# Dealing the side work of a graph-convolution and attention kernel to other slots of its step, and fetching the first half of x in slot 10 of the step before

## The chip, the core and the metric

One core of a Trainium2 chip runs the whole program. The metric is the device time of one execution in microseconds (us). TensorE (PE) does the matrix products, VectorE (DVE), ScalarE (ACT) and GpSimd (POOL) the elementwise work, and SyncE (SP) issues every DMA. SBUF is the working memory; PSUM, eight banks of 128 x 512 float32, is what PE writes. Each engine takes its own instructions in the order of the program and waits on semaphores for the others.

## The reference

The input x has 16 batches of 512 rows by 256 features, and one 512 x 512 graph `adj` is shared by all. Cut to what matters:

```python
deg_inv_sqrt = where(deg > 0, rsqrt(deg), 0)                    # deg = adj.sum(axis=1)
norm_adj = adj * deg_inv_sqrt[:, None] * deg_inv_sqrt[None, :]
y = layernorm(x + norm_adj @ (x @ weight) + bias)               # per batch
q, k, v = split(y @ w_qkv)                                      # 8 heads of 32
a = softmax(where(adj == 0, -inf, q @ k.T / sqrt(32)))
o = (a @ v) @ w_proj + b_proj
out = layernorm(y + o + layernorm(o) * ln_gamma + ln_beta)
```

## The kernel before

**Steps and slots.** The batches go through a software pipeline. Every engine runs `step(i)` for i from -2 to 17, and each step has 16 slots (`s` from 0 to 15). Step i does the scores of batch i. Beside them lies side work of its neighbours: of `first` = i + 2 the graph convolution, of `front` = i + 1 the transposition of y and q, k and v, of `last` = i - 1 the rest of the attention, and of `back` = i - 2 the output projection and the two last layernorms. What `s` an `if` names sets the order of the work; no scheduler moves anything.

**What stands in every slot.** PE computes two tiles of transposed scores (`score_t`, L464 and L467: first the mask through an identity, then q and k), then two tiles of plain scores (`score`, L444), and in odd slots one round of P times V (`weigh`, L480, 8 matmuls). DVE masks each plain tile and takes its row maximum (`mask_and_max`, L772), ACT takes exponentials of it (L593) and of the transposed tiles (L585). The plain scores of slot s wait for the row maxima of slot s - 1 (two PSUM banks), and the second transposed tile for ACT's exponential of slot s - 1 (three banks). So DVE and ACT can be about one slot late before PE stands still. In slots 2 and 10 there is one more link: `c_row_copy` (L762) copies a small tile of softmax constants out of a score bank, and the second score of that slot waits for it.

**The side work** shares two PSUM banks, `misc_bank(0)` and `misc_bank(1)`. A user fills its bank on PE, ACT copies the high part out (`yt_hi`, `stage_hi`, `z_hi`, `v`), DVE computes the low part (`yt_lo`, `stage_lo`, `z_lo`) or adds (`r_add` L705, `o_add` L715), and then the next user may write. Products are split into high and low parts, three matmuls for each product.

**Names that the argument uses.** `split_x` (L692, L694) makes the high and low part of x in four pieces; `ln1_finish` (L794 to L815) normalises y; `ln2_stats`, `ln2_rstd`, `ln2_add` (L835, L840), `ln3_stats` and `ln3_finish` (L853) are the last layernorms; `c_column` (L748 to L753) makes the softmax constants. On POOL, `add_bias` (L931) adds the bias to x, `add_o` (L939) adds o, and `add_beta` (L949) follows each half of `ln2_add`. SP moves q and k of a head group into `q_stack` and `k_stack` with three DMAs each (`load_stack`, L277), the constants with two (`load_c`, L262), x in two halves (`load_x`, L254) through one buffer `x_raw`, and the output (L284).

## Time and profile before

| | |
|---|---|
| times of three runs | 952.54, 954.25, 958.52 us; median 954.25 us |
| profiled execution: its time, its span | 956.08 us, 954.3 us |
| mean granted TensorE clock | 0.973 |
| busy: PE, DVE, ACT, POOL | 873.3, 785.0, 754.7, 139.4 us |

The span runs from the first to the last instruction; 1.8 us of the execution lie around it. In a timeline row, the first number is the start from the beginning of the span, the second the time from there to the end of the group, and brackets tell how long the engine had been idle and who released it. A pipelined engine's next instruction starts before the one ahead has ended, so costs are read from start to start. In the windows of a middle step the clock column is 1.00.

### The profile page before, as it was taken

How to read it: one execution, taken by the hardware profiler on the slowest of the kernel's cores; microseconds unless marked ns; L12 is line 12 of the kernel's file. 1: busy time of each engine (PE TensorE's matmuls, PEld its weight loads, DVE VectorE, ACT ScalarE, POOL GpSimd, SP SyncE). 2: the span in 40 equal slices, each digit the busy share in tenths (PEclk: the TensorE clock that was granted, in tenths of full speed). 3: DMA queues.
4: the chain of work that ended last, by engine and by line, in shares of the span. 5: the costliest groups of instructions: out<-in, count | busy, mean ns of one | idle time of the engine just before them, and what ended most of it. 6: DMA issues, size and time to landing. Idle time of an engine off the chain costs nothing.

```text
span 954.3 us, 15520 instructions
## 1 busy us (share of the span) xinstructions
PE 873.3 (92%) x4656; PEld 539.9 (57%) x4656; DVE 785.0 (82%) x2384; ACT 754.7 (79%) x1875; POOL 139.4 (15%) x115
## 2 busy tenths in 40 slices
PE   4667999999999999999999999999999999989792
PEld 4555656565565656565565656556565656545341
DVE  7566777889898988889898888989888898877855
ACT  4145888888888888888888888888888888899970
POOL 6201010112111110212111111211211021111111
PEclk8788999999999999999999999999999999999997
DMA  4287455462645655263555636164565626264001
GB/s 143 50 109 97 67 79 78 66 80 61 86 80 68 101 78 91 53 85 64 79 90 79 100 58 86 55 87 86 68 100 74 83 58 86 48 89 67 2 24 44
DMA packets 48866, 71.51 MB, mean 75 GB/s; under 512 B 5008, under 2 KB 23440, under 8 KB 48784
## 3 DMA queue, kind: packets, MB, share of 16 engines
q1 hardware_dynamic: 48784, 70.54, 48.0%
q8 instruction: 37, 0.61, 0.3%
q14 instruction: 45, 0.37, 0.2%
HBM read 11.27 MB, written 8.39 MB: 21 GB/s over the span
## 4 chain that ended last, share of the span: by engine, by line
PE 73%; DVE 13%; DMA 4%; ACT 4%; issue 4%; POOL 1%; SPq 1%; DVEq 0%; POOLq 0%
PE ps L313 24%; PE ps L480 11%; PE ps L464 10%; PE ps L467 10%; PE ps L444 10%; PE ps L339 8%; DVE neg_s L772 4%; DVE y L815 2%; ACT neg_s L593 2%; DVE stats L779 2%; DMA k_stack<-stage_lo 1%; DVE yt_lo L719 1%; ACT pt L585 1%; DMA q_stack<-c_rows 1%; DMA beta<-in_L_gnn_ln_beta 1%
## 5 line engine op out<-in xcount | busy, mean ns | idle before, releaser
L593 ACT ACTIVATE neg_s<-neg_s,neg_max 128x512 f32<-128x512 f32 x512 | 368.7, 722 | 66.3 <-DVE neg_max L772 64.8
L772 DVE CUSTOM_DVE_ANT_0 neg_s<-ps,negmask 128x512 f32<-128x512 f32 x512 | 332.5, 686 | 64.0 <-PE ps L444 34.9
L585 ACT ACTIVATE pt<-ps 128x512 f32<-128x512 f32 x512 | 274.1, 590 | 16.9 <-PE ps L467 16.7
L467 PE MATMUL ps<-q_stack,k_stack 98*128 98x512 f32 x512 | 268.9, 583 | 3.3 <-DMA q_stack<-c_rows 3.1
L464 PE MATMUL ps<-negmask_t,ident_b 128*128 128x512 bf16 x512 | 199.4, 389 | 7.2 <-ACT pt L585 7.2
L444 PE MATMUL ps<-k_stack,q_stack 96*128 96x512 f32 x512 | 173.1, 413 | 8.8 <-DVE neg_max L772 5.9
L480 PE MATMUL ps<-pt,v 128*32 128x512 f32 x1024 | 136.2, 604 | 0.0
L444 PEld LDWEIGHTS ps<-k_stack,q_stack 96*128 96x128 f32 x512 | 98.3, 193 | 45.0 <-DVE neg_max L772 17.2
L464 PEld LDWEIGHTS ps<-negmask_t,ident_b 128*128 128x128 bf16 x512 | 49.4, 96 | 118.6 <-issue 86.1
L467 PEld LDWEIGHTS ps<-q_stack,k_stack 98*128 98x128 f32 x512 | 102.6, 200 | 4.4 <-DMA q_stack<-c_rows 3.9
L931 POOL TENSOR_TENSOR xb<-x_raw,bias_g 128x512 f32<-128x512 f32 x31 | 39.9, 1288 | 438.0 <-DMA x_raw<-in_x 438.0
L593 ACT ACTIVATION_READ_ACCUMULATOR neg_s<-neg_s,neg_max 128x1 f32 x512 | 100.5, 196 | 0.0
L734 DVE SCALAR_TENSOR_TENSOR stage_lo<-ps,stage_hi 128x512 fp32r<-128x512 f32 x64 | 44.1, 690 | 42.4 <-ACT stage_hi L564 42.4
L949 POOL TENSOR_TENSOR yb<-y,beta 128x512 f32<-128x512 f32 x32 | 41.4, 1295 | 244.6 <-DVE o L840 244.6
L564 ACT ACTIVATE stage_hi<-ps 128x512 fp32r<-128x512 f32 x64 | 38.1, 596 | 37.7 <-PE ps L313 37.5
L339 PE MATMUL ps<-at_hi,x_hi 128*128 128x512 f32 x128 | 54.6, 427 | 4.8 <-DVE at_lo L660 4.8
L939 POOL TENSOR_TENSOR yb<-yb,o 128x512 f32<-128x512 f32 x32 | 41.0, 1281 | 112.2 <-DVE o L715 112.1
L313 PE MATMUL ps<-yt_hi,wq_hi 128*128 128x512 f32 x128 | 55.1, 431 | 1.4 <-DVE yt_lo L719 1.4
L313 PE MATMUL ps<-yt_lo,wq_hi 128*128 128x512 f32 x128 | 51.8, 404 | 0.0
L339 PE MATMUL ps<-at_lo,x_hi 128*128 128x512 f32 x128 | 51.8, 404 | 0.0
L313 PE MATMUL ps<-yt_hi,wq_lo 128*128 128x512 f32 x128 | 51.5, 403 | 0.0
L339 PE MATMUL ps<-at_hi,x_lo 128*128 128x512 f32 x128 | 51.5, 402 | 0.0
(94 smaller groups left out, 1401.1 us busy)
## 6 DMA issues: line engine op xcount, KB each, us to landing
q_stack<-stage_hi SPq DMA_DIRECT2D x64, 256.0 KB, 5.9
k_stack<-stage_hi SPq DMA_DIRECT2D x64, 256.0 KB, 8.2
q_stack<-stage_lo SPq DMA_DIRECT2D x32, 256.0 KB, 5.6
k_stack<-stage_lo SPq DMA_DIRECT2D x32, 256.0 KB, 9.8
out<-o SPq DMA_DIRECT2D x16, 512.0 KB, 3.2
x_raw<-in_x SPq DMA_DIRECT2D x31, 256.0 KB, 3.4
pt<-in_adj SPq DMA_DIRECT2D x2, 512.0 KB, 4.1
q_stack<-c_rows SPq DMA_DIRECT2D x64, 8.0 KB, 1.9
```

The costliest lines, as they stand in the source:

```text
L313: last = nc.tensor.matmul(dst, a, b, start=n == 0, stop=n == len(terms) - 1)
L339: last = nc.tensor.matmul(ps[:, misc_bank(c), :], p, q, start=half == 0 and n == 0, stop=half == 1 and n == len(terms) - 1)
L444: nc.tensor.matmul(ps[:, SA + turn % 2, :], q_stack[parity(b)][0:KS, g * J + j, t * P:(t + 1) * P], k_stack[parity(b)][0:KS, g * J + j, :] ...
L464: nc.tensor.matmul(ps[:, bank, :], ident_b[:, :], negmask_t[:, m, :], start=True, stop=False)
L467: nc.tensor.matmul(ps[:, bank, :], k_stack[parity(b)][0:KC, h, m * P:(m + 1) * P], q_stack[parity(b)][0:KC, h, :], start=False, stop=True) ...
L480: last = nc.tensor.matmul(ps[j * HD:(j + 1) * HD, AV, :], v[:, parity(b), m, h * HD:(h + 1) * HD], pt[:, u % PT_RING, j % 2, :], start=m = ...
L585: nc.scalar.activation(pt[:, u % PT_RING, n, :], ps[:, st_bank(u, n)[0], :], ACT.Exp).then_inc(p_exp, 1)
L593: nc.scalar.activation(neg_s[:, k % MS_RING, :], neg_s[:, k % MS_RING, :], ACT.Exp, bias=neg_max[:, parity(b), col], scale=-1.0, accum_out ...
L734: nc.vector.scalar_tensor_tensor(stage_lo[:, which, :], ps[:, misc_bank(2 * g + which), :], (SCALE, 1.0)[which], stage_hi[:, which, :].bit ...
L772: nc.vector.tensor_tensor_reduce(out=neg_s[:, k % MS_RING, :], in0=ps[:, SA + (k if k < 4 else k + 1 if k < 20 else k + 2) % 2, :], in1=ne ...
L939: nc.gpsimd.tensor_tensor(yb[:, parity(b), tiles, :], yb[:, parity(b), tiles, :], o[:, tiles, :], ALU.add).then_inc(yo_set, 1)
L949: nc.gpsimd.tensor_tensor(yb[:, parity(b), tiles, :], y[:, parity(b), tiles, :], beta[:, :].unsqueeze(1).to_broadcast([P, 2, D]), ALU.add) ...
```

## The change

The tensors, the arithmetic and what every slot holds by itself stay as they are. What changes is the slot of the side work (s of the step; w marks the odd slots, which hold a `weigh` too):

| slot | PE's side work before | PE's side work now |
|---|---|---|
| 0 | second half of v (batch i) | first half of v (batch i) |
| 1 w | first half of the projection | second half of v |
| 2 | none | first half of the projection |
| 3 w | both transpositions of y | second half of the projection |
| 4 | second half of the projection | both transpositions of y |
| 5 w | q, group 0 | none |
| 6 | k, group 0 | q, group 0 |
| 7 w | aggregation | k, group 0 |
| 8, 9 w, 10 | aggregation | aggregation |
| 11 w | q, group 1 | aggregation |
| 12 | k, group 1 | q, group 1 |
| 13 w, 14 | GCN product | GCN product |
| 15 w | first half of v (batch i + 1) | k, group 1 |

ACT's and DVE's parts follow a slot later. On DVE `ln2_stats` goes from slots 3 and 5 to 4 and 6, the second `ln2_add` from slot 10 to 9, `ln3_stats` from 13 to 11, `ln3_finish` from 15 to 13, `z_lo` from 9 and 11 to 10 and 12, the second `o_add` from 5 to 4, the first from 2 to 3. `ln1_finish` stays in slot 2, `c_column` and `c_row_copy` stay in 9, 10, 1 and 2. The GCN product swaps its two banks. In step -1 the GCN product and v were in slots 11 to 14; now v of batch 0 stands in step 0. On SP, k of group 1 is loaded at the next step's start, and the first half of x in slot 10 of the step before, behind the constants.

```diff
@@ SP @@
             def step(i):
-                if not first_step(i):
-                    load_x(minus(i, -2), 0)
+                if i != 0:
+                    load_stack(i, 1, 1)
...
                 load_c(i, 0)
+                load_x(minus(i, -3), 0)
                 if not filling(i):
                     load_stack(minus(i, -1), 1, 0)
-                    load_stack(minus(i, -1), 1, 1)
                 store(minus(i, 2))
@@ PE, waits @@
-                    if c == 1:
-                        wait(pe, v_set, upto(2, minus(b, 1), 2))
-                        pe.wait_ge(y_set, upto(T, b, T))
-                    else:
-                        wait(pe, o_set, upto(2, minus(b, 3), 1))
+                    wait(pe, v_set, upto(2, minus(b, 1), c + 1))
+                    wait(pe, o_set, upto(2, minus(b, 3), c + 1))
+                    pe.wait_ge(y_set, upto(T, b, T))
...
-                    else:
-                        wait(pe, o_set, upto(2, minus(b, 1), 2))
-                        pe.wait_ge(v_set, clipped(2, minus(b, -2), 2))
-                        pe.wait_ge(yt_lo_set, clipped(C, minus(b, -3), 1))
+                    wait(pe, o_set, upto(2, minus(b, 1), h + 1))
+                    pe.wait_ge(v_set, clipped(2, minus(b, -2), h + 1))
@@ PE, slots @@
-                    if s == 0 and i != 0:
-                        values(i, 1)
...
-                    if s in (1, 4):
-                        project(back, s // 4)
-                    if s == 3:
+                    if s in (0, 1):
+                        values(i, s)
+                    if s in (2, 3):
+                        if i == 0:
+                            queries_keys(0, 1, s - 2)
+                        project(back, s - 2)
+                    if s == 4:
+                        transpose_y(front, 0)
                         transpose_y(front, 1)
-                        transpose_y(front, 0)
-                    if s in (5, 6):
-                        queries_keys(front, 0, s - 5)
...
+                    if s in (6, 7):
+                        queries_keys(front, 0, s - 6)
@@ DVE, slots @@
-                    if s in (3, 5):
-                        ln2_stats(back, s // 4)
+                    if s in (4, 6):
+                        ln2_stats(back, s // 6)
                     if s == 7:
                         ln2_rstd(back)
-                    if s in (8, 10):
-                        ln2_add(back, s // 2 - 4)
+                    if s in (8, 9):
+                        ln2_add(back, s - 8)
+                    if s == 11:
+                        ln3_stats(back)
                     if s == 13:
-                        ln3_stats(back)
-                    if s == 15:
                         ln3_finish(back)
```

**Order on PE.** Before, slots 3 and 4 of a middle step, from the plain scores of slot 3 on (`ps<-ident,y` is the transposition, `ps<-wp_hi,ot_hi` the projection):

```order
L444 MATMUL ps<-k_stack,q_stack 128x512 [waits row_max] x2
L480 MATMUL ps<-pt,v 32x512 [waits p_exp]
L480 MATMUL ps<-pt,v 32x512 x3
L369 MATMUL ps<-ident,y 128x128 [waits y_set,v_set]
L369 MATMUL ps<-ident,y 128x128 x3
L369 MATMUL ps<-ident,y 128x128 [waits o_set]
L369 MATMUL ps<-ident,y 128x128 x3
L464 MATMUL ps<-negmask_t,ident_b 128x512 [waits p_exp]
L467 MATMUL ps<-q_stack,k_stack 128x512 [waits c_loaded1]
L464 MATMUL ps<-negmask_t,ident_b 128x512 [waits p_exp]
L467 MATMUL ps<-q_stack,k_stack 128x512
L444 MATMUL ps<-k_stack,q_stack 128x512 [waits row_max] x2
```

The next row there is the projection, which waits for `yt_lo_set`. Now, slots 4 and 5, from the plain scores of slot 4 on (the line numbers are those of the changed kernel):

```order
L438 MATMUL ps<-k_stack,q_stack 128x512 [waits row_max] x2
L368 MATMUL ps<-ident,y 128x128 [waits y_set,o_set,v_set]
L368 MATMUL ps<-ident,y 128x128 x3
L368 MATMUL ps<-ident,y 128x128 [waits y_set,o_set,v_set]
L368 MATMUL ps<-ident,y 128x128 x3
L458 MATMUL ps<-negmask_t,ident_b 128x512 [waits p_exp]
L461 MATMUL ps<-q_stack,k_stack 128x512
L458 MATMUL ps<-negmask_t,ident_b 128x512 [waits p_exp]
L461 MATMUL ps<-q_stack,k_stack 128x512
L438 MATMUL ps<-k_stack,q_stack 128x512 [waits row_max] x2
L474 MATMUL ps<-pt,v 32x512 [waits p_exp]
L474 MATMUL ps<-pt,v 32x512 x3
```

The transpositions stand a slot later, and behind them come only the tiles of slots 5 and 6 until q waits for `yt_lo_set`.

**Order on DVE.** Before, from `c_column` in slot 9 to `c_row_copy` in slot 10:

```order
L748 TENSOR_TENSOR c_col<-neg_max,ln_sums 128x16
L751 CAST c_parts<-c_col 128x16
L753 TENSOR_TENSOR c_parts<-c_col,c_parts 128x16
L772 ISA neg_s,neg_max<-ps,negmask 128x512
L772 ISA neg_max 128x1
L772 ISA neg_s,neg_max<-ps,negmask 128x512
L772 ISA neg_max 128x1
L719 TENSOR_TENSOR z_lo<-ps,z_hi 128x512
L762 CAST c_rows<-ps 32x128
```

Now, the same stretch:

```order
L735 TENSOR_TENSOR c_col<-neg_max,ln_sums 128x16
L738 CAST c_parts<-c_col 128x16
L740 TENSOR_TENSOR c_parts<-c_col,c_parts 128x16
L759 ISA neg_s,neg_max<-ps,negmask 128x512
L759 ISA neg_max 128x1
L759 ISA neg_s,neg_max<-ps,negmask 128x512
L759 ISA neg_max 128x1
L822 SCALAR_TENSOR_TENSOR o<-o,mean_var,gamma 128x256 x2
L827 SCALAR_TENSOR_TENSOR o<-o,rstd,yb 128x256 x2
L749 CAST c_rows<-ps 32x128
```

The four rows of the second `ln2_add` (two pairs) stand ahead of the copy where one `z_lo` stood.

## Rows read from the trace of the kernel before

**Rows 1.** The page, part 1: busy time and share of each engine.

```profile
PE 873.3 (92%) x4656; PEld 539.9 (57%) x4656; DVE 785.0 (82%) x2384; ACT 754.7 (79%) x1875; POOL 139.4 (15%) x115
```

**Rows 2.** Window of one step: stretch, length; PE, PEld, DVE, ACT, POOL busy; clock; DMA.

```profile
337.97:392.60 54.63, 53.30 (x291) 32.92 (x291) 47.91 (x149) 46.38 (x117) 7.69 (x6) 1.00 0.51 78
```

**Rows 3.** Waits, ten steps (228.66 to 775.52): engine, releaser, total us, times, longest.

```profile
PE ps L313 <- DVE yt_lo L719: 8.9, 11, 0.8
PE ps L369 <- DVE y L815: 4.8, 10, 0.5
...
DVE stage_lo L734 <- ACT stage_hi L564: 27.3, 30, 1.5
```

**Rows 4.** Timeline of PE, end of slot 3 and slot 4.

```profile
387.79 1.07 PE L480 MATMUL ps<-pt,v 128*32 128x512 f32 x8
389.34 1.07 PE L369 MATMUL ps<-ident,y 128*128 128x128 f32 x8 [0.49 <-DVE y L815]
390.24 0.38 PE L464 MATMUL ps<-negmask_t,ident_b 128*128 128x512 bf16 x1
...
391.15 0.63 PE L444 MATMUL ps<-k_stack,q_stack 96*128 96x512 f32 x2
392.60 0.36 PE L313 MATMUL ps<-wp_hi,ot_hi 128*128 128x256 f32 x1 [0.82 <-DVE yt_lo L719]
```

**Rows 5.** Timeline of PE: the first matmul of slots 7 to 10.

```profile
346.22 0.39 PE L464 MATMUL ps<-negmask_t,ident_b 128*128 128x512 bf16 x1
...
350.20 0.39 PE L464 MATMUL ps<-negmask_t,ident_b 128*128 128x512 bf16 x1
...
352.98 0.39 PE L464 MATMUL ps<-negmask_t,ident_b 128*128 128x512 bf16 x1
...
357.06 0.38 PE L464 MATMUL ps<-negmask_t,ident_b 128*128 128x512 bf16 x1
```

**Rows 6.** Timeline of DVE, slots 5 to 10.

```profile
340.93 0.69 DVE L772 CUSTOM_DVE_ANT_0 neg_s<-ps,negmask 128x512 f32<-128x512 f32 x1 [0.58 <-PE ps L444]
...
342.16 0.75 DVE L779 BATCH_NORM_STATS2 stats<-o 128x6 f32<-128x256 f32 x2
...
343.50 0.35 DVE L692 TENSOR_SCALAR x_hi<-x_raw,d_inv 128x256 fp32r<-128x256 f32 x1
...
344.29 0.68 DVE L734 SCALAR_TENSOR_TENSOR stage_lo<-ps,stage_hi 128x512 fp32r<-128x512 f32 x1
...
345.48 0.68 DVE L772 CUSTOM_DVE_ANT_0 neg_s<-ps,negmask 128x512 f32<-128x512 f32 x1
...
353.00 0.88 DVE L835 SCALAR_TENSOR_TENSOR o<-o,mean_var,gamma 128x256 f32<-128x256 f32 x2
...
354.58 0.17 DVE L748 TENSOR_TENSOR c_col<-neg_max,ln_sums 128x16 f32<-128x16 f32 x1
...
355.00 1.14 DVE L753 TENSOR_TENSOR c_parts<-c_col,c_parts 128x16 fp32r<-128x16 f32 x1
356.06 0.68 DVE L772 CUSTOM_DVE_ANT_0 neg_s<-ps,negmask 128x512 f32<-128x512 f32 x1
...
357.88 0.27 DVE L762 CAST c_rows<-ps 32x128 fp32r<-32x128 f32 x1
```

**Rows 7.** Timeline of DVE, slots 1 and 4.

```profile
383.39 0.92 DVE L692 TENSOR_SCALAR x_hi<-x_raw,d_inv 128x256 fp32r<-128x256 f32 x1
...
391.77 1.28 DVE L719 TENSOR_TENSOR yt_lo<-ps,yt_hi 128x512 fp32r<-128x512 f32 x2
```

**Rows 8.** Timeline of POOL: `add_beta` in slot 9, `add_bias` in slot 1.

```profile
354.81 1.29 POOL L949 TENSOR_TENSOR yb<-y,beta 128x512 f32<-128x512 f32 x1 [12.41 <-DVE o L840]
...
382.87 1.30 POOL L931 TENSOR_TENSOR xb<-x_raw,bias_g 128x512 f32<-128x512 f32 x1 [20.09 <-DMA x_raw<-in_x]
```

**Rows 9.** Timeline of PE: the first plain scores of step 0.

```profile
56.62 0.69 PE L444 MATMUL ps<-k_stack,q_stack 96*128 96x512 f32 x2 [0.76 <-DMA k_stack<-stage_lo]
```

**Rows 10.** Timeline of DVE: the last batch's first `o_add`, in step 17.

```profile
938.42 0.69 DVE L715 TENSOR_TENSOR o<-ps,bias_p 128x512 f32<-128x512 f32 x1 [3.03 <-DMA out<-o]
```

More of the change, by code:

```diff
@@ L350, in gcn @@
                         pe.wait_ge(z_lo_set, upto(C, b, C))
-                        if b != 1:
-                            wait(pe, qk_lo_set, upto(2 * G, minus(b, 1), h + 3))
-                    rows, dst = slice(t * P, (t + 1) * P), ps[:, misc_bank(h), n * D:(n + 1) * D]
+                        if h == 1 and b != 1:
+                            wait(pe, qk_lo_set, upto(2 * G, minus(b, 1), 3))
+                    rows, dst = slice(t * P, (t + 1) * P), ps[:, misc_bank(1 - h), n * D:(n + 1) * D]
                     last = split_sum(dst, [((z_hi[:, c, rows], z_lo[:, c, rows]), (wg_hi[:, c, :], wg_lo[:, c, :]))
@@ L382, in queries_keys @@
                         pe.wait_ge(z_lo_set, clipped(C, minus(b, -1), which + 1))
-                    elif which:
-                        wait(pe, o_set, upto(2, minus(b, 3), 2))
+                        if which:
+                            pe.wait_ge(r_set, clipped(2, minus(b, -1), 1))
                     cols = slice(which * D + g * P, which * D + (g + 1) * P)
```

101 lines of the change are left out of this document (47 added, 54 removed).

## The prediction

> **What bounds the kernel now.** I read the busy shares first [rows 1]: PE is busy for 92% of the span and DVE for 82%. The rest of PE is mostly the start and the end, because one window of a middle step shows PE busy for 53.30 of 54.63 us, at the full clock, with DVE at 47.91 and ACT at 46.38 [rows 2]. So a middle step is bound by PE, and what a reshuffle can win is what PE waits. The table of waits tells for whom [rows 3]: in ten steps 8.9 us for `yt_lo` and 4.8 us for the normalised y. Both stand in slots 3 and 4. In the timeline [rows 4] the eight matmuls of `weigh` start at 387.79 and the transpositions at 389.34, 1.55 us later, where such a group itself takes about 1.05, so 0.5 us are lost for y. In slot 4 the plain scores start at 391.15 and the projection at 392.60. Two score matmuls take 0.46 (0.63 for the pair, less the 0.17 by which the transpositions' 1.07 exceeds the 0.90 to the next start), so 1.0 us is lost for `yt_lo`. Two small waits of plain scores, in slots 3 and 10, add an estimated 0.3. A step loses 1.8 us, and without waits would take 52.8.
>
> **What the change removes.** y is ready in slot 2 as before, but is transposed in slot 4 behind 2.85 + 4.0 us of work with two projections in it, so the wait for y goes: 0.5 us. The projection no longer waits for `yt_lo`; q does, two slots of PE after the transpositions, so that wait goes as well: 1.0 us. Slot 2 gets side work, so row maxima there are in time: most of the 0.3. PE's own work is the same 52.8 us. Removed: 1.8 us a step.
>
> **What is late next.** The side work of PE became thinner where DVE's became thicker. Slots 4, 5 and 6 hold on PE the transpositions, nothing, and q. I add PE from the first plain score of slot 4 to the second one of slot 10: scores 0.46, transpositions 0.90 [rows 4]; slot 5, which is 0.91 for the transposed tiles (390.24 to 391.15 [rows 4]), 0.46 for the plain ones and about 1.1 for `weigh`, 2.5; slot 6 like the former slot 8, 2.78 [rows 5]; slots 7 to 9 of unchanged make, 346.22 to 357.06, 10.84 [rows 5]; then 0.91 and 0.23 to the second score of slot 10. The sum is 18.6 us.
>
> DVE has in the same stretch, start to start:
> - six pairs of `mask_and_max` at 1.23 (340.93 to 342.16 [rows 6]): 7.4
> - `ln2_stats` twice, the second with its aggregation 1.34 (342.16 to 343.50 [rows 6]), the first half as much, 0.67: 2.0
> - `split_x` twice at 0.79 (343.50 to 344.29 [rows 6]): 1.6
> - `yt_lo` for both halves, 1.28 less the overlap of 0.08 [rows 7]: 1.2
> - one `ot_lo` and two `stage_lo`; two such take 1.19 (344.29 to 345.48 [rows 6]): 1.8
> - `ln2_rstd`, three tiny operations, an estimated 0.6
> - `ln2_add` twice at 1.58 (353.00 to 354.58 [rows 6]): 3.2. The second was behind the copy before
> - `c_column` 1.48 (354.58 to 356.06 [rows 6]) and the copy, 0.27 and a hop of 0.07 to PE [rows 6]: 1.8
>
> That is 19.6 us. It begins 0.53 us after the first score of slot 4 (a score matmul and the hop to DVE) and has three places where it waits for ACT: `yt_lo`, `ot_lo` and the second `stage_lo`. DVE loses 27.3 us in ten steps on `stage_lo`, 0.9 for each of 30 waits [rows 3]; the low end is 0. Here ACT has its thick slots (copies of y, q and k) beside DVE's, and DVE arrives late itself, so I take 0.2 each, nearer to zero: 0.6. Together 20.7 us against PE's 18.6. PE can't run away from DVE by more than a slot, so it pays the difference, 2.1 us, and nearly all of it at one place: the second plain score of slot 10, which waits for the copy behind the second `ln2_add`. Some 0.1 of it lies in a wait that was there before; I take 2.0.
>
> So a full step loses 1.8 us less and 2.0 us more: **+0.2 us** a step. The ends are 1.4 (no wait for ACT) and 4.1 (0.9 us at each of three), which makes -0.4 to +2.3 a step. Twelve steps (2 to 13) have all neighbours live: +2.4 us, from -5 to +28.
>
> **Blocks by POOL.** In [rows 6] the subtraction of `c_column` takes 1.14 us on a tile of 128 x 16, where the operation at 354.58 on such a tile takes 0.17. It starts 0.19 us behind POOL's `add_beta` [rows 8] and ends with it. `add_beta` is released by the first `ln2_add`, and `c_column` follows that in the new order too, so the 1.48 us stay in the sum; without the block it would be 0.96 less. In slot 1 `x_hi` takes 0.92 us [rows 7] beside `add_bias` [rows 8], and 0.35 elsewhere [rows 6]. Now x comes some 25 us earlier, so `add_bias` runs in slot 14 or 15 beside operations on PSUM, and 0.57 us of DVE are freed in slot 1. There PE has about 4.1 us of work to DVE's 2.7, so I count it at 0; counted in full it would be -6.8 in twelve steps.
> The Trainium skill (SBUF — State Buffer, section "Who interferes with whom") says that a DVE instruction with two SBUF inputs, or in a 2-port mode, and a GpSimd instruction exclude each other on a shared pair of ports, and that the second to start fully blocks. The trace agrees in both places. By that rule the block in slot 9 is a cost of the order, which this change keeps just where it makes DVE's stretch the longer one.
>
> **The other moves.** The x transfer takes 3.4 us by the page's part 6 and now has five slots to land; it starts behind the constants and ahead of three q transfers, costs nobody anything and, in a middle step, nobody waited for it on DVE before. K of group 1 is staged in slot 0 and needed in slot 8, eight slots of 3.4 us later. The constants of slot 10 queue behind six stack transfers and come about 1 us later against their need than before; I see no stall.
> Start: v of batch 0 (12 + 12 matmuls, 1.4 us a half: slot 8's 2.78 less 1.37 without side work [rows 4, 5]) was done while PE had to wait for k anyway, with 0.76 us left over before the scores at 56.62 [rows 9]. Now it stands in step 0. That costs 0 where DVE bounds step 0, 2.8 where PE does; I take +1.5.
> Steps 14 and 15: half of v leaves a step and one product goes to a slot without others; between -3 and +1, I take -1.
> End: the last batch's first `o_add` waits 3.03 us until the previous batch's output has left `o` [rows 10]. `ln3_finish` of that batch moves from slot 15 to 13, ahead of the last `ot_lo`, so its store starts some 2 us sooner, the last `ot_lo` 0.5 later: -1.8, between -3 and 0.
>
> **Sum.** 2.4 + 1.5 - 1 - 1.8 = +1.1 on a span of 954.3, 955.4. The profiled execution's own time was 956.08, 1.8 above the median 954.25; with the same 1.1 the median comes to **955.4 us**. A difference under 1% is about what a measurement of this kernel can't tell from no change.
>
> **Rivals.**
> 1. *The waits go and DVE keeps up*, chance 0.20. For it: DVE has 6.7 us of room in a step [rows 2], and my stretch leaves out any work that is late today for other reasons. Without the waits for ACT and without POOL's block the new wait is 2.0 - 0.6 - 0.96 = 0.4, so a step wins 1.4, twelve win 17, with the rest 937 us; half of that is 946. Against it: the block of `c_column` has a cause that stays.
> 2. *DVE and ACT fall further behind in slots 5 to 10*, chance 0.13, slower. Place: the copies of y in slot 5 follow a row exponential on ACT and precede the next; `yt_lo` waits there, and everything behind it down to slot 10's second score. Price: 0.9 us for each of three waits instead of 0.2, 2.1 us a step, 25 in twelve: 980; half of it 968. It decides against the kernel as soon as the new wait exceeds 2.6 us a step.
> 3. *The change doesn't do what it says*, chance 0.03: PE still waits for `yt_lo` before q in slot 6. It has 3.9 us from the transpositions on (slot 5, then 0.91 and 0.46), where both halves would need 3.0 by [rows 4] (390.24 to 392.60, and 0.6 for the second half). Were 0.5 left, 961.
>
> **How the numbers follow.** The forecast has 0.64, with a range of its own of 948 to 962 (0.6 us a step either way). To hold 8 in 10 I take half of rival 1 and part of 2: 944 to 965. Faster by over 1% (below 944.7) 0.17: most of rival 1. Slower by over 1% (above 963.8) 0.14: rival 2 and a tail of the forecast. The rest, 0.69, is within 1%.
>
> **What would show it.** After the change PE's waits for y and for `yt_lo` should be gone from the table, and one for `c_rows` should stand there with 1.5 to 2 us a step, in slot 10. DVE's mask of slot 8 should start 2.3 us or more after the slot's first matmul, where it started 1.57 after it (353.00 less a pair of 1.23, against 350.20 [rows 5, 6]). `x_hi` should take 0.35 everywhere in a middle step, the subtraction of `c_column` still over 1 us in slot 9. A middle step of 54.0 to 55.4 us confirms the sum; under 53.6 DVE's chain is over-counted, over 55.6 ACT is in it. The last `o_add` should wait about 1 us or less for the store. I am wrong if slot 10 shows no wait.

## The result and the profile after

The changed kernel takes 969.3 us (median of six runs, 967.52 to 970.09), the kernel before 955.45 us in the same session (six runs, 952.54 to 958.52). The ratio is 1.0131, with a 95% interval of 1.0110 to 1.0152: **slower by 1.3%**. The prediction had 955.4 us and a range up to 965. The profiled execution took 968.43 us with a span of 965.5 us, against 954.3 before, so 11.2 us of span have to be found.

First the middle step, since the largest terms of the prediction were there. The view is the window of one step of the changed kernel, with the columns of [rows 2]:

```profile
444.96:499.62 54.66, 53.18 (x292) 32.89 (x290) 47.50 (x148) 46.72 (x117) 7.73 (x6) 1.00 0.51 79
```

54.66 us stand against 54.63 in [rows 2]: nothing was lost there, and nothing was won. The table of waits for steps 5 to 13 (335.18 to 827.88) says why; it answers to [rows 3]:

```profile
PE ps L438 <- DVE c_rows L749: 7.9, 9, 0.9
PE ps L446 <- DVE neg_max L759: 5.3, 9, 0.6
```

PE's waits for `yt_lo` and for y are gone from it, and two others of about the same sum stand there, 0.88 and 0.59 us a step (in the kernel before they were 0.8, 0.5 and 0.1). The timelines of VectorE and of PE show where, in slots 8 to 10, and answer to [rows 5, 6]. First VectorE:

```profile
465.77 0.68 DVE L759 CUSTOM_DVE_ANT_0 neg_s<-ps,negmask 128x512 f32<-128x512 f32 x1
...
468.99 1.15 DVE L740 TENSOR_TENSOR c_parts<-c_col,c_parts 128x16 fp32r<-128x16 f32 x1
470.06 0.68 DVE L759 CUSTOM_DVE_ANT_0 neg_s<-ps,negmask 128x512 f32<-128x512 f32 x1
...
471.27 0.87 DVE L822 SCALAR_TENSOR_TENSOR o<-o,mean_var,gamma 128x256 f32<-128x256 f32 x2
472.07 0.87 DVE L827 SCALAR_TENSOR_TENSOR o<-o,rstd,yb 128x256 f32<-128x256 f32 x2
472.86 0.27 DVE L749 CAST c_rows<-ps 32x128 fp32r<-32x128 f32 x1
```

and PE's two places of idle time there, with the first matmul of slot 8:

```profile
463.38 0.39 PE L458 MATMUL ps<-negmask_t,ident_b 128*128 128x512 bf16 x1
...
470.89 0.27 PE L446 MATMUL ps<-ident,c_parts 128*32 128x128 f32 x1 [0.59 <-DVE neg_max L759]
473.19 0.50 PE L438 MATMUL ps<-k_stack,q_stack 96*128 96x512 f32 x1 [0.88 <-DVE c_rows L749]
```

The mask of slot 8 starts 2.39 us after the slot's first matmul. The 1.15 us of the small `c_parts` subtraction delay the mask of slot 9, and with it PE's transposition (0.59); the second `ln2_add` (471.27 to 472.86) stands ahead of the copy of `c_rows`, and PE's second plain score of slot 10 waits for that (0.88).

So the 11.2 us lie elsewhere. A ruler for this is PE's transposition of `c_parts` in slot 1 of each step. From one to the next:

| stretch | before | after | difference |
|---|---|---|---|
| start to slot 1 of step 1 | 112.7 | 116.0 | +3.3 |
| step 1 | 53.14 | 52.87 | -0.3 |
| steps 2 to 4 | 163.9 | 166.3 | +2.4 |
| steps 5 to 13 | 492.2 | 492.7 | +0.5 |
| step 14 | 50.21 | 53.29 | +3.1 |
| step 15 | 42.18 | 43.28 | +1.1 |
| from there to the end | 39.92 | 41.09 | +1.2 |

One half of a projection (1.45 us) stood before the mark and now stands behind it; it comes in with step 2 and goes out with the end. Step 1 is therefore 1.2 us longer in truth and the end 0.3 us shorter.

**The start.** PE in step 0, the first plain score and the scores of slot 12, answering to [rows 9]:

```profile
53.97 0.70 PE L438 MATMUL ps<-k_stack,q_stack 96*128 96x512 f32 x2 [4.29 <-DMA k_stack<-stage_lo]
...
94.67 0.80 PE L461 MATMUL ps<-q_stack,k_stack 98*128 98x512 f32 x1 [4.92 <-DMA q_stack<-c_rows]
```

The first scores come 2.6 us sooner than in [rows 9], after a longer wait, since v no longer stands in the shadow of that load. The second wait the kernel before has too, shorter, and it ends within 0.2 us of the same time. Here is its row, and under it the DMA issues of SyncE that lead to it (start, time to issue):

```profile
94.87 0.50 PE L467 MATMUL ps<-q_stack,k_stack 98*128 98x512 f32 x1 [3.13 <-DMA q_stack<-c_rows]
```

```profile
82.67 0.60 SPq L277 DMA_DIRECT2D k_stack<-stage_lo  x1
87.72 1.22 SPq L262 DMA_DIRECT2D q_stack<-c_rows  x2
```

The same two issues in the changed kernel:

```profile
83.40 0.60 SPq L277 DMA_DIRECT2D k_stack<-stage_lo  x1
85.75 1.22 SPq L262 DMA_DIRECT2D q_stack<-c_rows  x2
```

`c_rows` was issued 2 us sooner and landed no sooner: 8.9 us from issue to PE's score against 7.2. The DMA issues between 78 and 97 us, with the median time from issue to landing in the last column, tell why; first the kernel before, then the changed one:

```profile
k_stack<-stage_lo SPq DMA_DIRECT2D x1, 256.0 KB, 10.4
q_stack<-c_rows SPq DMA_DIRECT2D x2, 8.0 KB, 5.9
```

```profile
k_stack<-stage_lo SPq DMA_DIRECT2D x1, 256.0 KB, 9.7
q_stack<-c_rows SPq DMA_DIRECT2D x2, 8.0 KB, 7.9
```

The last `k_stack` part landed at 93.0 us before and at 93.1 us now, and the first `c_rows` transfer 0.1 us behind it both times. The six stack transfers land one after another, about 2.0 us apart, and the first of them was issued at 78.8 us in both kernels. The landing stands as a gate in step 0, and PE now reaches it with less done: the queries of group 1 stood ahead of it (slot 11) and stand behind it (slot 12). From the gate to the mark it takes 21.3 us against 17.8. Of the 3.5 us, 1.45 are those queries; the rest is TensorE's clock. The window shows it at its lower level of 1.2 GHz from 92.5 us on, within the wait of 4.92 us, and for 4.6 us behind it; before, with a wait of 3.13 us, it was at 2.4 GHz throughout (columns as above):

```profile
92.50:99.30 6.80, 4.62 (x11) 3.30 (x11) 1.91 (x5) 2.01 (x4) 0.00 (x0) 0.50 0.10 24
```

**Steps 3, 14 and 15.** Three more stretches at about half clock, one in step 3 and two in step 14:

```profile
252.80:256.40 3.60, 3.60 (x11) 2.19 (x9) 1.49 (x5) 1.84 (x6) 0.74 (x1) 0.53 1.08 125
853.60:857.20 3.60, 3.60 (x10) 1.70 (x10) 3.26 (x10) 2.77 (x7) 1.27 (x1) 0.53 1.06 127
870.71:874.12 3.41, 3.41 (x14) 1.83 (x6) 0.46 (x2) 1.68 (x5) 0.00 (x0) 0.50 0.83 181
```

The first comes behind the two waits of slots 9 and 10 and makes step 3 1.6 us longer than its neighbours. The second starts in slot 9 of step 14, behind the wait for the mask, which the kernel before has too, a little shorter. Its row, and then that of the changed kernel:

```profile
847.08 0.27 PE L452 MATMUL ps<-ident,c_parts 128*32 128x128 f32 x1 [1.86 <-DVE neg_max L772]
```

```profile
853.52 0.29 PE L446 MATMUL ps<-ident,c_parts 128*32 128x128 f32 x1 [2.24 <-DVE neg_max L759]
```

From the mark of step 14 to this row it takes 25.6 us against 25.1, from this row to the next mark 27.65 against 25.1, and both stretches at half clock lie in the second part, where the kernel before has none. In step 15, at full clock, PE's wait for the copy of `c_rows` is most of the 1.1 us:

```profile
906.81 0.49 PE L438 MATMUL ps<-k_stack,q_stack 96*128 96x512 f32 x1 [0.88 <-DVE c_rows L749]
```

**The end.** VectorE and PE after the last scores; it answers to [rows 10]:

```profile
943.82 1.38 DVE L840 TENSOR_SCALAR o<-o,mean_var,rstd 128x256 f32<-128x256 f32 x4
945.12 0.68 DVE L706 TENSOR_TENSOR ot_lo<-ps,ot_hi 128x512 fp32r<-128x512 f32 x1
948.88 0.69 DVE L702 TENSOR_TENSOR o<-ps,bias_p 128x512 f32<-128x512 f32 x1 [3.08 <-PE ps L314]
```

```profile
945.95 0.55 PE L314 MATMUL ps<-wp_hi,ot_hi 128*128 128x256 f32 x1 [2.29 <-DVE ot_lo L706]
```

The wait of 3.03 us for the store [rows 10] has gone. In its place `ot_lo` waits behind `ln3_finish`, PE idles 2.29 us (1.53 before), and the projection runs at the lower clock (945.8 to 949.2 us) for most of its 4.5 us. That stretch decides the end. In five other profiles with this end TensorE stays at 2.4 GHz through the projection (e2_copy9, e8_betalate, e9_edges, e10_all, e13_start), and from the last mark on they take 39.6 to 39.7 us; the eight with 3.4 us at 1.2 GHz there, this one among them, take 41.0 to 41.2.

### The profile page after: what moved, and what is told of

Its sections match the earlier page's. It is cut to its first block and busy times, and to the rows that moved or that the text cites. A ratio compares the mean times of both kernels' runs of the same rounds, so it can differ in the third digit from the quotient of the medians.

```text
span 965.5 us, 15534 instructions
## 1 busy us (share of the span) xinstructions
PE 879.2 (91%) x4656; PEld 541.9 (56%) x4656; DVE 778.8 (81%) x2384; ACT 760.1 (79%) x1875; POOL 140.4 (15%) x115
## 5 line engine op out<-in xcount | busy, mean ns | idle before, releaser
L438 PE MATMUL ps<-k_stack,q_stack 96*128 96x512 f32 x512 | 175.8, 413 | 24.2 <-DVE c_rows L749 11.5
L922 POOL TENSOR_TENSOR xb<-x_raw,bias_g 128x512 f32<-128x512 f32 x31 | 39.9, 1288 | 273.5 <-DVE y L692 197.9
L340 PE MATMUL ps<-at_lo,x_hi 128*128 128x512 f32 x128 | 51.4, 402 | 0.0
```

The source lines that it names most:

```text
L340: last = nc.tensor.matmul(ps[:, misc_bank(c), :], p, q, start=half == 0 and n == 0, stop=half == 1 and n == len(terms) - 1)
L438: nc.tensor.matmul(ps[:, SA + turn % 2, :], q_stack[parity(b)][0:KS, g * J + j, t * P:(t + 1) * P], k_stack[parity(b)][0:KS, g * J + j, :] ...
```

## The experiments

The ratios are each to the kernel before in the same session, with the 95% interval; times in different sessions are compared by their ratios. "Step" is the mean of steps 5 to 13 by the same ruler (before 54.69, after 54.74 us).

### The second `ln2_add` back in slot 10, and the copy in slot 9

```
-                    if s in (8, 9):
-                        ln2_add(back, s - 8)
+                    if s in (8, 10):
+                        ln2_add(back, s // 2 - 4)
```

> The changed kernel with one edit on VectorE: the second `ln2_add` goes from slot 9 back to slot 10, where it stood before the change; nothing else moves. Theory A (my prediction's mechanism): in the middle step PE now waits 0.9 us in slot 10 for `c_rows` and 0.6 us in slot 9 for `neg_max`, because the 1.6 us of `ln2_add` stand ahead of `c_row_copy`. Without them there both waits go and little comes in their place: steps 5 to 13 go from 54.75 us to 53.2 to 53.8 us, step 3 loses its stretch at half clock (56.3 to below 55 us), step 14 its 2.2 us wait and what follows it (53.3 to about 50.5 us); in all 17 to 20 us off 965.5 us of span, 945 to 950 us on the clock of the result, below the kernel before. Rival B (VectorE has no room anywhere in slots 4 to 12): the 1.6 us come back as waits for `neg_max` in slots 10 to 12; the step stays within 0.3 us of 54.75 us, the time within 1% of 969 us. Rival C (the step is held by PE's own work and the gaps are fed by something else): step unchanged although the two waits are gone.

This kernel is e1_add10: 956.73 us, ratio 0.9993 (0.9976 to 1.0011): the whole loss is gone. The step is 53.92 us, mostly 53.7. Step 14 is 51.4. PE's waits in the middle steps (335 to 817):

```profile
PE ps L446 <- DVE neg_max L759: 5.3, 9, 0.7
PE ps L461 <- DMA q_stack<-c_rows: 1.7, 2, 0.9
```

The 0.88 us for the copy are gone; the wait for the mask stayed, which I had expected to go as well, and the time is 957 us where I had expected 945 to 950. A new wait stands there too, for the landing of `c_rows` by DMA, in two of the nine steps.

In the second kernel `ln2_add` stays in slot 9 and the copy goes ahead of it:

```
-                    if s == 10:
-                        c_row_copy(i, 0)
...
+                    if s == 9:
+                        c_row_copy(i, 0)
                     if s in (8, 9):
                         ln2_add(back, s - 8)
```

> The changed kernel with `c_row_copy` of group 0 moved on VectorE from the head of slot 10 to the end of slot 9, ahead of the second `ln2_add`, which stays in slot 9. It tells the copy's place behind `ln2_add` from the amount of VectorE work in slots 4 to 10. If only the place counts: the wait for `c_rows` (0.9 us a step) goes and the mask of slot 10 comes as it did, the step falls by 0.7 to 0.9 us to about 53.9 us, the time to about 958 us. If the amount counts (theory A: the whole chain of slots 4 to 10 is full), the wait for `c_rows` goes but one for the mask (`neg_max`) of slot 10 of about the same length takes its place: step 54.5 to 54.9 us, time 965 to 970 us.

This one is e2_copy9: 954.31 us, ratio 0.9981 (0.9963 to 0.9999), step 53.95, as with the first edit. The alternative that I had given theory A, a wait for slot 10's mask in place of the one for the copy, didn't come; the table (331.27 to 816.85) has

```profile
PE ps L446 <- DVE neg_max L759: 5.2, 9, 0.6
PE ps L461 <- DMA q_stack<-c_rows: 2.0, 2, 1.0
```

So the copy's place is what counted: VectorE isn't full in slots 4 to 10, its chain was only last at the one operation that stands at its end and that PE waits for. In steps 9 and 12 the wait for the landing takes its place, 1.0 us long, and these two gain nothing. Of the new slots themselves a middle step gains 0.75 us, 1.0 in most.

### The start and the end by themselves

The filling step (the step ahead of step 0) with its old slots, and group 1 of batch 0 in slots 0 and 1 (all on the changed kernel; PE's part of the edit):

```
+                    if filling(i):
+                        if s in (11, 12):
+                            gcn(first, 2 * s - 22)
+                            gcn(first, 2 * s - 21)
+                        if s in (13, 14):
+                            values(front, s - 13)
```

> The changed kernel with the filling step (the one before batch 0's scores end up in the middle of the pipeline) and the group-1 queries and keys of batch 0 in the slots of before: transposes in slot 3, queries and keys in 5 and 6, aggregation in 7 to 10, the graph layer in 11 and 12, the values of batch 0 in 13 and 14, and group 1 of batch 0 in slots 0 and 1 of step 0. All other steps keep the new slots. Theory: of the 11.2 us lost, 3.3 us were lost up to slot 1 of step 1 (116.0 against 112.7 us), because PE's work on the values and on group 1 of batch 0 now stands behind the landing of the `c_rows` rows at 94.7 us; with the old fill the marker of step 1 comes at 112.5 to 114 us and the time falls by 2 to 3.5 us, to 966 to 967 us. Rival: the loss is in how TensorE's clock fell in this execution (half clock at 92.5 to 99.3 us) or in steps 0 and 1 themselves, and the marker stays at 115 to 117 us.

e3_oldfill takes 967.48 us, ratio 1.0107 (1.0083 to 1.0130), about 2 us less than the changed kernel, with intervals that overlap. The mark of step 1 stayed at 116.8 us, and the score of slot 12 waited still:

```profile
96.16 0.79 PE L460 MATMUL ps<-q_stack,k_stack 98*128 98x512 f32 x1 [5.03 <-DMA q_stack<-c_rows]
```

In the profile the start gained nothing, so the values of batch 0, on which my term for the start rested, are the smaller part: 2 us by the times, none by the mark.

The last two passes with their old slots:

```
+                    if s in (1, 4) and i >= LAST:
+                        project(back, s // 4)
```

> The changed kernel with the last two passes of the loop (after the last batch's scores) in the slots of before: output projection in slots 1 and 4, `o_add` in 2 and 5, `ln2_add` in 8 and 10, the last normalization in 13 and 15. Theory: of the 41.0 us from slot 1 of that pass to the end, against 39.9 us before, the extra 1.1 us come from ScalarE standing idle while both halves of the projection run back to back, from `ot_lo` behind `ln3_finish`, and from the projection at half clock behind that wait; the old slots bring the tail back to 39.5 to 40.3 us and the time down by 0.7 to 1.5 us. Rival: the gain is paid back because the store of batch 14 then starts later and the last `o_add` waits for its landing, as it did before (3.0 us): tail 40.5 to 41.5 us, time unchanged.

e4_oldlast takes 969.38 us, ratio 1.0133 (1.0106 to 1.0160): no gain, with an interval of 2.6 us either way. The tail is 39.9 us, as long as in the kernel before, and the half projection stands ahead of the mark again as there. The profiled execution also had 6.8 us at the lower clock in step 15 (46.4 us), so the run by itself doesn't settle the end term.

### Queries of group 1 ahead of the gate

On the kernel with the copy in slot 9:

```
-                    if s in (12, 15) and not filling(i):
-                        queries_keys(front, 1, s // 15)
+                    slots = (11, 15) if i == 0 else (11, 12) if i == B - 2 else (12, 15)
+                    if s in slots and not filling(i):
+                        queries_keys(front, 1, slots.index(s))
```

> The kernel e2_copy9 (the changed kernel with `c_row_copy` at the end of slot 9; 954.3 us, span 951.5 us) with one more edit: in step 0 the queries of group 1 go from slot 12 back to slot 11, and in step 14 the queries and keys of group 1 from slots 12 and 15 back to 11 and 12. Theory: in both steps PE stands at the first score of slot 12 until `c_rows` has landed by DMA (4.9 us in step 0; 0.6 to 1.9 us in step 14, the longest where it shows), since the 1.45 us of queries that stood ahead of that score in the kernel before now stand behind it, and step 14 has no aggregation to fill in. With them ahead again, each of the two places gives back up to 1.4 us: the marker of step 1 comes 1 to 2 us earlier (116.5 to about 115), the second half of step 14 goes from 25.6 us to 24.2 to 25 us; time down by 1 to 3 us. Rival: the waits only shrink where VectorE's chain comes last (the transposition's 2.2 us wait for the mask in step 14 stands in both), and nothing moves: within 0.5 us.

e5_fill11 takes 953.43 us, ratio 0.9960 (0.9941 to 0.9980), runs from 946.8 to 955.3. Its interval overlaps that of e2_copy9 (0.9981), and the profiled execution shows none: PE still waits 4.23 us in step 0, the mark is at 117.2, step 14 takes 51.59. Inconclusive; those queries are not the whole of it.

### The prefetch of x

The changed slots without it (on e2_copy9), and it alone on the kernel before:

```
+                if not first_step(i):
+                    load_x(minus(i, -2), 0)
...
-                load_x(minus(i, -3), 0)
```

> The kernel e2_copy9 with the first half of x fetched at the start of its step again, as in the kernel before; slots unchanged. Theory (my prediction): in the middle step the prefetch costs and gives nothing that PE waits for; `x_hi` goes back from 0.35 to 0.9 us where the bias addition of GpSimd runs beside it, 0.5 us a step on VectorE; with VectorE's slots 1 to 4 no longer waited for, the step stays within 0.3 us of 53.7 us. Rival A (the prefetch costs): the x transfer, issued right behind `c_rows`, shares the DMA engines with it, and the waits for `q_stack<-c_rows` seen in 2 of 9 middle steps (1.0 us each) and 1 to 2 us of the 5 us wait in step 0 are its price: without it steps 9 and 12 fall from 54.8 to 53.7 us, the marker of step 1 comes 1 us or more earlier, time down by 2 to 4 us. Rival B (the prefetch pays): without it the `yt_lo` wait of the kernel before (0.8 us) is back in part, the step grows by 0.5 to 0.9 us and the time by 6 to 11 us.

e6_noprefetch takes 1041.07 us, ratio 1.0892 (1.0867 to 1.0918): 87 us more than with it, 6.6 a step. None of my three expectations was near. VectorE's and PE's waits (357.56 to 902.82):

```profile
DVE x_hi L680 <- DMA x_raw<-in_x: 40.9, 9, 4.8
PE ps L439 <- DVE c_rows L750: 38.9, 9, 4.6
```

SyncE issues in order, and at the step's start stands the `k_stack` transfer of group 1, which the new slots put there; x queues behind it:

```profile
473.32 1.20 SPq L277 DMA_DIRECT2D k_stack<-stage_hi  x2
474.56 0.61 SPq L277 DMA_DIRECT2D k_stack<-stage_lo  x1
475.27 0.55 SPq L254 DMA_DIRECT2D x_raw<-in_x  x1
```

```profile
482.21 1.38 DVE L680 TENSOR_SCALAR x_hi<-x_raw,d_inv 128x256 fp32r<-128x256 f32 x1 [4.54 <-DMA x_raw<-in_x]
...
484.04 0.27 DVE L750 CAST c_rows<-ps 32x128 fp32r<-32x128 f32 x1
```

x lands 6.8 us after its issue, 0.7 us behind the last of those three. `x_hi` of slot 1 waits 4.5 us, the copy of `c_rows` of slot 2 stands behind it on VectorE, and PE waits for the copy, 4.3 us a step. Behind that wait TensorE is at 1.2 GHz for 3.4 or 6.8 us in each of these nine steps, to which I put the rest of the 6.6 us without a run of its own.

> The kernel before with only the prefetch of the change: the first half of x is fetched behind the `c_rows` load of the preceding step, all slots as before. It tells which part of the change took away PE's 0.8 us wait for `yt_lo`. If the wait came from `x_hi` at 0.92 us behind the late x transfer, `x_hi` falls to 0.35 us and the wait by 0.3 to 0.6 us a step: time down by 3 to 7 us. If it came from the slots alone, nothing moves: within 1 us.

The edit takes the two lines with `load_x(minus(i, -2), 0)` out of the kernel before and puts `load_x(minus(i, -3), 0)` behind `load_c(i, 0)`. e7_onlyprefetch takes 956.27 us, ratio 0.9999 (0.9980 to 1.0017). `x_hi` fell from 539 to 344 ns in the mean of steps 5 to 13, and PE's waits are those of before to the tenth (328.64 to 820.44):

```profile
PE ps L312 <- DVE yt_lo L718: 7.3, 9, 0.8
PE ps L368 <- DVE y L814: 4.3, 9, 0.5
```

The table of e6_noprefetch, the new slots without the prefetch, has neither of the two. So both waits were removed by the slots alone. The prefetch is worth nothing with the old slots, and the new ones can't do without it.

### GpSimd's addition held back

On e2_copy9:

```
                     if h == 0:
                         pool.wait_ge(y_set, upto(T, b, T))
+                        pool.wait_ge(c_step, upto(3 * G, b, 3))
```

> The kernel e2_copy9 with GpSimd's first addition of beta held back until VectorE has finished the last subtraction of `c_parts` (one more wait on GpSimd, no other edit). In e2_copy9 this 128x16 subtraction takes 1.16 us when that addition runs beside it, and PE waits 0.56 us a step for the mask behind it. Theory: the two engines hold each other up; held back, `c_parts` takes 0.2 us, the wait of 0.56 us goes and the step falls from 53.7 to 53.1 to 53.4 us, time down by 3 to 7 us. Rival: the addition then starts with the first mask of slot 9 or the `c_row_copy` and `ln2_add` behind it and slows one of these by as much: `c_parts` short, another operation longer by 0.5 to 1 us, the time unchanged within 1.5 us.

e8_betalate takes 953.85 us, ratio 0.9971 (0.9955 to 0.9987), not apart from e2_copy9. The mechanism is there, the gain is not. The subtraction on VectorE went from 664 to 176 ns in the mean of both groups; here it is, with PE's waits (328.48 to 816.91):

```profile
L740 DVE TENSOR_TENSOR c_parts<-c_col,c_parts 128x16 fp32r<-128x16 f32 x18 | 3.2, 176 | 0.6
```

```profile
PE ps L461 <- DMA q_stack<-c_rows: 7.3, 9, 1.7
```

The mask is in time, and now the landing of `c_rows` at slot 12 comes last, with 0.8 us a step: the wait only moved. What sets that landing is the same as in step 0. In the kernel before, the first `c_rows` transfer of slot 10 lands 1.8 us after its issue in most middle steps, 0.6 to 1.3 us behind the last `k_stack` part. In the changed kernel it takes 4.0 to 4.6 us, in e2_copy9 5.6 to 6.1, in e8_betalate 6.4 to 7.0, and lands within 0.5 us of that part each time: the new slots put the stack transfers later.

### Old slots at the edges

Transposes, queries, keys, values, aggregation and graph layer one slot earlier, as before the change, in the filling step, step 0 and step 14; the core of it, on PE:

```
+        def early(i):
+            return i in (-1, 0, B - 2)
...
+                    e = early(i)
+                    if s in (6 - e, 7 - e):
+                        queries_keys(front, 0, s - 6 + e)
...
+                    if s in ((11, 12) if e else (12, 15)) and not filling(i):
+                        queries_keys(front, 1, s % 11 if e else s // 15)
```

> The changed kernel with the slots of before for queries, keys, values, transposes, aggregation and graph layer in three steps only: the filling step (-1), step 0 and step 14 (with the group-1 queries and keys of batch 0 in slots 0 and 1 of step 0, and those of batches 1 and 15 in slots 11 and 12). The other 13 steps keep the new slots, `c_row_copy` stays behind `ln2_add`. Theory: about 7 of the 11.2 us lost lie in these edges (3.3 us up to slot 1 of step 1, 3.1 in step 14, 1.1 in step 15), because PE's work and the stack transfers there stand one slot later relative to the landing of `c_rows`: time down by 4 to 7 us, to 962 to 965 us; the marker of step 1 at 112 to 114 us, step 14 below 52 us. Rival: the edges lose by `c_row_copy` behind `ln2_add` (step 14) and by where TensorE's clock falls to half (start); then the time falls by less than 2 us.

e12_afteredges takes 961.71 us, ratio 1.0054 (1.0035 to 1.0072): 7.4 us less by the ratios (0.0077 of 955). The mark of step 1 is at 110.3 us, sooner than I had expected; step 14 takes 52.9 us, which isn't below 52. PE's wait at the gate is 1.72 us, and the window from there to the mark is at full clock with no loss:

```profile
92.33 0.50 PE L467 MATMUL ps<-q_stack,k_stack 98*128 98x512 f32 x1 [1.72 <-DMA q_stack<-c_rows]
```

```profile
92.33:110.30 17.97, 17.86 (x105) 12.34 (x106) 13.28 (x43) 15.63 (x39) 1.29 (x1) 1.00 0.66 90
```

17.97 us against 17.8 before and 21.3 after the change. Which edge it was:

> The changed kernel with the old slots in the filling step and step 0 alone (e12_afteredges without its edit of step 14). By the start's share in the profiles (marker of step 1 at 110.3 us in e12_afteredges against 116.0 to 118.0 us in four kernels with the new start) it carries most of the 7.6 us: time down by 5 to 7 us, to 962.5 to 964.5 us. By the rival, that the landing of `c_rows` in step 0 varies by as much from run to run, 1 to 3 us.

> The changed kernel with the old slots of transposes, queries and keys in step 14 alone. In e12_afteredges step 14 took 52.9 us against 53.3 in the changed kernel, both with a stretch at half clock behind the 2.2 us and 0.9 us waits of its slots 9 and 10: 0.4 to 1.5 us, time 968 to 969 us. If step 14 carried its 3.1 us by the slots of its queries and keys, the time falls by 2 to 3 us, to about 966.5 us.

e13_start, with `early(i)` for -1 and 0: 963.12 us, ratio 1.0060 (1.0042 to 1.0079), 6.8 us less than the change. e14_step14, with 14 alone: 968.64 us, ratio 1.0116 (1.0094 to 1.0138), 1.4 us less by the ratios, 0.7 by the medians, with an interval of 2 us either way. Against e3_oldfill (1.0107) e13_start is 4.5 us lower, with intervals that don't overlap, and these belong to step 0. There the `k_stack` transfer is issued further ahead of `c_rows` again:

```profile
81.97 0.61 SPq L280 DMA_DIRECT2D k_stack<-stage_lo  x1
88.12 1.22 SPq L265 DMA_DIRECT2D q_stack<-c_rows  x2
```

```profile
93.99 0.50 PE L467 MATMUL ps<-q_stack,k_stack 98*128 98x512 f32 x1 [2.10 <-DMA q_stack<-c_rows]
```

Over the sixteen profiles (before, after and the fourteen variants) the score of slot 12 in step 0 comes 5.7 to 9.6 us after the issue of `c_rows`, and 10.2 to 12.4 us after that of the last `k_stack` part. The landings are closer still: in each of them the first `c_rows` transfer lands within 0.5 us of the last `k_stack` part, though 4.4 to 7.9 us after its own issue, and the second 0.2 to 2.0 us later. The rows ride behind the stack transfers.

### The combinations

The edges on e2_copy9, the held-back addition on top, and x queued behind the last stack transfer on top of that:

```
-                load_x(minus(i, -3), 0)
                 if not filling(i):
                     load_stack(minus(i, -1), 1, 0)
                     if early(i):
                         load_stack(minus(i, -1), 1, 1)
+                load_x(minus(i, -3), 0)
```

> The same edges on the kernel e2_copy9 (954.3 us). By the theory of the edges it gains what e12_afteredges gains less what e2_copy9 had taken of step 14 already: 3 to 5 us, 949.5 to 951.5 us, 0.6% below the kernel before. By the rival within 1.5 us of 954.3 us.

> e9_edges with GpSimd's first addition of beta held back behind `c_parts`, as in e8_betalate (which moved e2_copy9 by -0.5 us: PE's wait for the mask, 0.56 us a step, turned into one for the landing of `c_rows`, 0.8 us). If the landing of `c_rows` binds each middle step, nothing more comes: within 1 us of e9_edges, and the best of the kernels at 949 to 951 us.

> e10_all with the prefetch of x queued behind the last stack transfer of the step instead of right behind `c_rows`. Theory A (the x transfer slows `c_rows`, which was issued just ahead of it): the 0.8 us wait for `c_rows` in each middle step shrinks or goes, step from 53.7 to 52.9 to 53.3 us, time down by 4 to 9 us, to about 943 us. Theory B (the landing of `c_rows` takes its 7 us from the stack transfers ahead of it or on its own): the wait stays, time within 1 us of e10_all. Theory C (x then comes too late, as where it was fetched at the start of the step and cost 6 to 7 us a step): slower by 10 us or more.

| kernel | median us | ratio (95%) |
|---|---|---|
| e9_edges | 948.81 | 0.9926 (0.9901 to 0.9952) |
| e10_all | 945.63 | 0.9888 (0.9861 to 0.9915) |
| e11_xlate | 942.16 | 0.9853 (0.9822 to 0.9883) |

The edges gain 5.3 us on this kernel too (0.9981 to 0.9926). Of e10_all I had expected nothing, of e11_xlate at least 4 us by theory A. Each of the next two is about 3 us below the one ahead of it, with intervals that overlap, so each by itself isn't shown; the last is 1.5% below the kernel before. In e11_xlate PE's wait for the rows went from 7.7 to 6.2 us in nine steps (325.28 to 809.55), and the step from 54.12 to 53.81 us, not to the 52.9 to 53.3 of theory A; more than half of that difference is a stretch of 3.4 us at 1.2 GHz in step 12 of e10_all:

```profile
PE ps L467 <- DMA q_stack<-c_rows: 6.2, 8, 1.7
```

The x transfer behind `c_rows` is at most a small part of that wait. In e11_xlate too the first `c_rows` transfer of each middle step lands within 0.3 us of the last `k_stack` part, as theory B has it.

## Why the prediction was wrong

**Removed, 1.8 us a step: right in kind, 1.4 in size.** The waits for y and `yt_lo` left the table altogether, by the slots and not by the prefetch (e7_onlyprefetch). The table of before had 0.8, 0.5 and 0.1 a step for them.

**VectorE's chain ends last, 2.0 us a step: right place, 1.5 in size, in two pieces.** I had put all of it at the second score of slot 10. There it was 0.88, where I had asked for 1.5 to 2; 0.59 came a slot earlier, at the transposition behind the blocked `c_parts`, a place that I hadn't named. The mask of slot 8 came 2.39 us into its slot, where I had asked for 2.3 or more. A step changed by +0.05 us against +0.2, and steps 2 to 13 together by +2.9 against +2.4, 1.6 of it step 3's stretch at half clock. My reading that VectorE had 19.6 us of work there and was full was wrong all the same: e2_copy9 shows that with the copy ahead of `ln2_add` the same work makes PE wait no longer for VectorE than at the mask of slot 9.

**Rival 1, that VectorE keeps up, did not come,** in part for the reason I gave: the blocked `c_parts` is 0.59 of the 1.5 us, the copy's place the rest. Its price wasn't reached either. With the copy ahead of `ln2_add` the step falls by 0.75 to 1.0 us where rival 1 had 1.4, and the time is 954.3 us where it had 937.

**"The constants of slot 10 come about 1 us later against their need, I see no stall": put at nothing, and wrong.** I priced the six stack transfers ahead of them at 1 us. The landing of `c_rows` follows the last of these, which the new slots moved back: 4.0 to 4.6 us from issue to landing in a middle step, where it had been 1.8 in most. In the changed kernel itself the wait for the copy hides this in the middle steps; with that wait gone it is 1.0 us in two steps of nine (e2_copy9), and with the mask in time 0.8 us in the mean of all (e8_betalate). In step 0 it is the gate.

**Blocks by GpSimd: right for `c_column`** (1.15 us in slot 9; `add_beta` had started 0.19 us ahead of the subtraction, at 468.80). e8_betalate shows it with nothing else moved: held back, the addition leaves the subtraction at 0.18 us. The Trainium skill (SBUF — State Buffer, section "Who interferes with whom") says that a VectorE instruction with two SBUF inputs and a GpSimd instruction exclude each other on a shared pair of ports and that the later one waits; the runs agree. "`x_hi` 0.35 everywhere" held but for one of 0.39 in a step.

**"The x transfer costs nobody anything": not refuted, and half the story.** Issued later (e11_xlate) it leaves the time about 3 us lower, with intervals that overlap. I asked what the prefetch costs and not what would happen to x without it. It is worth 6.6 us a step with these slots (e6_noprefetch), since SyncE's queue has a stack transfer at the step's start.

**Start, +1.5 (0 to 2.8): this step failed.** It measured +3.3 to the mark and +1.2 in step 1. I counted only v leaving the shadow of a load, and taking that back (e3_oldfill) brings about 2 us by the times and none by the mark. In step 0 I moved the queries, keys and their transfers a slot without asking what they are moved against. Their transfers now stand close ahead of the `c_rows` rows, the gate of slot 12, whose landing they set, and PE had less to do ahead of it. The wait grew from 3.1 to 4.9 us and the clock fell within it. e12_afteredges and e13_start gave 7.4 and 6.8 us back, more than this profile shows at the start; the marks of the kernels with the new start lie between 114.6 and 118.5 us, those with the old start between 110.3 and 113.3. Why step 1 is 1.2 us longer stays open: it is so with the old edges too.

**Steps 14 and 15, -1 (-3 to +1): measured +4.2, the largest miss on the span.** No aggregation fills slots 8 to 11 of step 14. The wait of slot 9 stood there before, 1.9 us of the 2.2; what is new behind it is 6.8 us at half clock. That goes with the copy's place: the six profiles with the copy behind `ln2_add` have 6.8 to 10.2 us at 1.2 GHz in step 14, the seven without it at most 3.4 (e6_noprefetch, with its own waits, left aside), the kernel before none. I had counted PE's work and neither its idle time nor the clock. By the step's length the copy's place takes 2 us (e1_add10 and e2_copy9, 51.4 and 51.3 us). A share of the slots of the queries and keys isn't shown: step 14 takes 52.9 us with the old ones (e12_afteredges, e14_step14) and 52.5 to 54.1 in the four profiles with the new ones.

**End, -1.8 (-3 to 0): measured -0.3.** The store's wait went as I said, and the delay of `ot_lo` by 0.8 us was in the sum at 0.5. In the five profiles with the projection at full clock the end comes to -1.7. The 1.4 us between are the projection at the lower clock, which the sum didn't have.

On the span the forecast was 955.4 us and the result 965.5. Of the 10.1 us between them 3.0 lie in the start and step 1, 5.2 in steps 14 and 15, 1.5 in the end, and 0.5 in steps 2 to 13. All my ranges for the edges were of work moved, none held a wait at a gate or the clock behind it. The other executions of the changed kernel took 967.5 to 970.1 us at a mean granted clock of 0.960 to 0.965, against 0.970 in the profiled one; where their clock fell is open. In the profiles of the variants with the copy behind `ln2_add` such a longer step (56.3 us) stands in step 3, 5 or 8, or in none of the middle steps. Steps 9 and 12 are 1.1 us longer than the other middle steps where these take 53.7. There the second `c_rows` transfer lands 1.4 us behind the first and in the others 0.2 to 0.8 (e2_copy9); why, is open. In e8_betalate they are 2.6 us longer, with 3.4 us at 1.2 GHz in each.

## What to carry to other kernels

When slots are moved, walk the pipeline's first and last steps as well as the middle: where neighbours are missing, a transfer that is in time in the middle can be the gate, and work moved behind it cost its full length here. Ask too what was issued ahead of a small transfer, and not only when it is issued itself. Where VectorE ends a chain last, look first at what stands between the last producer and the one small copy that TensorE waits for; its place was worth 13 to 14 us here by the ratios, 11.5 to 11.9 of it in steps 2 to 13 by the profiles. Ask of each transfer that a change moves what would hold if it had stayed, in the order of the queue's issues.

## What the runs showed of the hardware

The length of TensorE's wait at the gate of step 0 doesn't by itself tell what the granted clock does. With a wait of 3.13 us (before) and of 1.72 us (e12_afteredges) it stayed at 2.4 GHz; with 2.05, 2.10 and 2.57 us (e10_all, e13_start, e7_onlyprefetch) it was at 1.2 GHz for 3.4 us; with 4.92 us (after) for 6.8 us, of which 4.6 lay behind the wait. Behind two waits of 0.58 and 0.88 us, 2 us apart, it was at 1.2 GHz for 3.4 us in one middle step, though the same two waits stand in all the others without it. That stretch cost 1.6 us in step 3; one over the last projection cost 1.4 us.

Six transfers of 256 KB in step 0 landed one after another, 1.8 to 2.1 us apart in fifteen of the sixteen profiles (1.2 to 3.2 in e1_add10). A transfer of 8 KB issued behind them landed within 0.5 us of the last, 4.4 to 7.9 us after its own issue; where the last had landed already it took 1.8 us (slot 10 of most middle steps of the kernel before).

A subtraction on 128 x 16 elements took 1.15 us beside GpSimd's addition and 0.18 when that waited for it.
